# Gated cross-attention with experts on one core: float16 parts with a scale found on the chip, and two expert products that leave PSUM by another way

## What was changed

The second norm's transposed activations, the expert weights and the gate weights are held as two float16 parts and no longer as two float32r parts. The weights are scaled by a power of two before they are split. The power comes from the largest absolute weight: VectorE reduces it, TensorE transposes it, VectorE takes the exponent, TensorE spreads it over the partitions. The expert weights' power is taken back in the gate's factor `ffn_scale`, the gate's own in its first operation. The gate is computed untransposed, in twelve matmuls of 8 columns, so that ScalarE's copy and the two transposes go, and VectorE has one operation more (13 for 12). Of the eight expert products of a row (number i: half t = i % 2 of the tokens, experts 2c and 2c+1 with c = i // 2), numbers 2 and 3, that is experts 2 and 3, leave PSUM by ScalarE, multiplied by the gate's weight, to a tile `scaled`; GpSimd adds them to `bias_sum` in two operations. VectorE adds the other six.

```diff
+SCALED = (2, 3)
+ADDED = [i for i in range(PAIRS) if i not in SCALED]
-GATE_OPS = 12
+GATE_OPS = 13
-        we_hi, we_lo = sb("we_hi", [P, KC, E * D], F32R), sb("we_lo", [P, KC, E * D], F32R)
-        gw_hi, gw_lo = sb("gw_hi", [P, KC, P], F32R), sb("gw_lo", [P, KC, P], F32R)
+        we_hi, we_lo = sb("we_hi", [P, KC, E * D], F16), sb("we_lo", [P, KC, E * D], F16)
+        gw_hi, gw_lo = sb("gw_hi", [P, KC, E], F16), sb("gw_lo", [P, KC, E], F16)
-        x2T_hi, x2T_lo = sb("x2T_hi", [P, 2, KC, N], F32R), sb("x2T_lo", [P, 2, KC, N], F32R)
+        x2T_hi, x2T_lo = sb("x2T_hi", [P, 2, KC, N], F16), sb("x2T_lo", [P, 2, KC, N], F16)
...
 # GpSimd
+            def add_scaled(b, u):
+                pool.wait_ge(bias_copied, b + 1)
+                pool.wait_ge(expert_scaled, 4 * b + 4)
+                pool.tensor_tensor(bias_sum[:, u], bias_sum[:, u], scaled[:, 0], ALU.add).then_inc(scaled_added, 1)
+                pool.wait_ge(scaled_added, 2 * b + 1)
+                pool.tensor_tensor(bias_sum[:, u], bias_sum[:, u], scaled[:, 1], ALU.add).then_inc(scaled_added, 1)
             def add_biases(b, u):
-                pool.wait_ge(bias_copied, b + 1)
-                pool.wait_ge(expert_added, 16 * b + 16)
+                pool.wait_ge(scaled_added, 2 * b + 2)
+                pool.wait_ge(expert_added, 2 * len(ADDED) * (b + 1))
...
                 if has(s, -3):
+                    add_scaled(f, fu)
                     add_biases(f, fu)
                 if has(s, 0):
                     q_low(b)
 # ScalarE
-            def gateT_copy(b):
-                act.wait_ge(gateT_in_psum, b + 1)
-                at_least(act, gate_in_psum, b)
-                act.activation(gateT[:], G_GATE[0:E, 0:N], ACT.Identity, bias=gb_cols[:]).then_inc(gateT_done, 1)
+            def scale_expert(b, u, i, r):
+                t, c = i % T, i // T
+                act.wait_ge(expert_in_psum, 8 * b + i + 1)
+                act.wait_ge(gate_op, GATE_OPS * b + GATE_OPS)
+                at_least(act, scaled_added, 2 * b)
+                for j in range(2):
+                    act.activation(scaled[:, j, t, :], BANK[product_banks(r)[i]][:, j * D:(j + 1) * D], ACT.Copy,
+                                   scale=comb[:, u, t, 2 * c + j:2 * c + j + 1]).then_inc(expert_scaled, 1)
...
-                if s == 0:
+                if s == 1:
                     experts_high()
...
                     relus(m, 1)
+                if first:
+                    scale_expert(e, eu, 2, s - 2)
                 if has(s, 1) and s > 0:
                     first_norm(n, nu)
+                if first:
+                    scale_expert(e, eu, 3, s - 2)
 # TensorE
             def gate_scores(b, u):
-                mm = split_product(G_GATE[:, 0:N],
-                                   [(gw_hi[:, k, :], gw_lo[:, k, :], x2T_hi[:, u, k, :], x2T_lo[:, u, k, :])
-                                    for k in range(KC)])
-                mm.then_inc(gateT_in_psum, 1)
-            def gate_transposes(b):
-                pe.wait_ge(gateT_done, b + 1)
-                apart(pe)
                 for t in range(T):
-                    mm = pe.transpose(G_GATE[:, N + t * E:N + (t + 1) * E], gateT[:, t * P:(t + 1) * P], ident32[0:E, 0:E])
+                    rows = slice(t * P, (t + 1) * P)
+                    mm = split_product(G_GATE[:, t * E:(t + 1) * E],
+                                       [(x2T_hi[:, u, k, rows], x2T_lo[:, u, k, rows], gw_hi[:, k, :], gw_lo[:, k, :])
+                                        for k in range(KC)])
                 mm.then_inc(gate_in_psum, 1)
+            def largest_weight_transposed():
+                pe.wait_ge(w_amax_done, 2)
+                pe.transpose(BANK["e0"][0:2, 0:P], w_amax[:], ident32[:]).then_inc(w_amaxT_in_psum, 1)
+            def power_spread():
+                pe.wait_ge(w_top_done, 4)
+                pe.transpose(BANK["e1"][:, 0:2], w_spread[:], ident32[0:2, 0:2]).then_inc(w_spread_in_psum, 1)
 # VectorE
+            def largest_weights():                     # at the end of step 0
+                dve.wait_ge(we_loaded, 16 * KC)
+                dve.tensor_reduce(w_amax[:, 0:1], we_f[:].rearrange("p k n -> p (k n)"), AX.X, ALU.max, apply_absolute_value=True).then_inc(w_amax_done, 1)
+                dve.tensor_reduce(w_amax[:, 1:2], gw_f[:].rearrange("p k n -> p (k n)"), AX.X, ALU.max, apply_absolute_value=True).then_inc(w_amax_done, 1)
+            def power_of_largest():                    # four small operations, in step 1
...
+            def weight_scales():                       # three small operations, in step 1
...
+                    dve.scalar_tensor_tensor(out=we_lo[:, :, cols], in0=we_f[:, :, cols], scalar=w_scale[:, 0:1],
+                                             in1=we_hi[:, :, cols], op0=ALU.mult, op1=ALU.subtract).then_inc(we_lo_ready, 1)
...
                 if k == 1:
-                    ins = dve.tensor_scalar(gs[:], G_GATE[:, N:N + T * E].rearrange("p (t e) -> p t e", t=T), EPS, None,
-                                            ALU.max)
+                    ins = dve.scalar_tensor_tensor(out=graw[:], in0=G_GATE[:, 0:T * E].rearrange("p (t e) -> p t e", t=T),
+                                                   scalar=w_unscale[:, 1:2], in1=gb_rows[:].unsqueeze(1).to_broadcast([P, T, E]),
+                                                   op0=ALU.mult, op1=ALU.add)
                 elif k == 2:
+                    ins = dve.tensor_scalar(gs[:], graw[:], EPS, None, ALU.max)
...
                     add_mlp(m, mu, 0)
...
-                if first:
-                    add_expert(e_pair, e, eu, 2, 0, s - 2)
                 if mid:
                     second_norm_stats(m, mu, 0)
-                if first:
-                    add_expert(e_pair, e, eu, 2, 1, s - 2)
-                if mid:
                     add_mlp(m, mu, 1)
                     second_norm_stats(m, mu, 1)
                     second_norm_sums(m)
-                if first:
-                    add_expert(e_pair, e, eu, 3, 0, s - 2)
-                    add_expert(e_pair, e, eu, 3, 1, s - 2)
                 if mid:
                     second_norm(m, mu)
```

More of the change, by code:

```diff
@@ L51 @@
 QUAD = 32
-GATE_OPS = 12
+SCALED = (2, 3)
+ADDED = [i for i in range(PAIRS) if i not in SCALED]
+GATE_OPS = 13
+EXPONENT = 0x7F800000
+SMALLEST = 2.0 ** -100
+HEADROOM = 2.0 ** 10
 TIE = -1e-13
@@ L90, in gated_block @@
         b2g_rows = sb("b2g_rows", [P, D])
-        gb_cols = sb("gb_cols", [E, 1])
+        gb_rows = sb("gb_rows", [P, E])
+        w_amax, w_top, w_power = sb("w_amax", [P, 2]), sb("w_top", [2, 1]), sb("w_power", [2, 1])
+        w_spread = sb("w_spread", [2, P])
+        w_scale, w_unscale = sb("w_scale", [P, 2]), sb("w_unscale", [P, 2])
         b1_cols = sb("b1_cols", [P, HC])
@@ L137, in gated_block @@
         xn2 = sb("xn2", [P, T, D])
-        x2T_hi, x2T_lo = sb("x2T_hi", [P, 2, KC, N], F32R), sb("x2T_lo", [P, 2, KC, N], F32R)
-        gs, gshift, gexp, gcount, gfloor, gw = (
-            sb(n, [P, T, E]) for n in ("gs", "gshift", "gexp", "gcount", "gfloor", "gw"))
+        x2T_hi, x2T_lo = sb("x2T_hi", [P, 2, KC, N], F16), sb("x2T_lo", [P, 2, KC, N], F16)
+        graw, gs, gshift, gexp, gcount, gfloor, gw = (
+            sb(n, [P, T, E]) for n in ("graw", "gs", "gshift", "gexp", "gcount", "gfloor", "gw"))
         gdiff, gbeat = sb("gdiff", [P, T, E, E]), sb("gbeat", [P, T, E, E])
@@ L242, in product_banks, with evacuated @@
                     B - 1: ["t1", "e0", "e1", "s0", "s1", "t0", "t1", "e0"]}[r]
+        def evacuated(eng, b, i):
+            if i in SCALED:
+                at_least(eng, expert_scaled, 2 * len(SCALED) * b + 2 * SCALED.index(i) + 2)
+            else:
+                at_least(eng, expert_added, 2 * len(ADDED) * b + 2 * ADDED.index(i) + 2)
         def has(s, d):
@@ L475, in weights_high @@
                 act.wait_ge(w_loaded, 16 * WEIGHTS)
[L477 to L480, removed]
+                for hi, full in ((w1_hi, w1_f), (w2_hi, w2_f)):
                     act.activation(hi[:], full[:], ACT.Copy).then_inc(w_hi_ready, 1)
             def experts_high():
-                act.wait_ge(we_loaded, 16 * KC)
+                act.wait_ge(w_scale_done, 1)
                 for i in range(PARTS):
                     cols = slice(i * E * D // PARTS, (i + 1) * E * D // PARTS)
-                    act.activation(we_hi[:, :, cols], we_f[:, :, cols], ACT.Copy).then_inc(we_hi_ready, 1)
+                    act.activation(we_hi[:, :, cols], we_f[:, :, cols], ACT.Copy,
+                                   scale=w_scale[:, 0:1]).then_inc(we_hi_ready, 1)
+                act.activation(gw_hi[:], gw_f[:], ACT.Copy, scale=w_scale[:, 1:2]).then_inc(we_hi_ready, 1)
+                for i in (0, 2):
+                    rows = slice(i * QUAD, (i + 1) * QUAD)
+                    act.activation(eb_stack[rows], eb_f[rows], ACT.Copy, scale=w_scale[rows, 0:1]).then_inc(eb_hi_ready, 1)
             def xnT_high(b):
```

(74 more changed lines are left out.)

66 lines of the change are left out of this document (34 added, 32 removed).

## What the kernel has to compute

```python
def xattn(x, y, ...):                      # x is the layer norm of the input, y is 32 x 77 x 192
    q, k, v = x @ Wq + bq, y @ Wk + bk, y @ Wv + bv          # 16 heads of 16
    attn = softmax(q k^T / 4)
    h = relu(attn v @ W1 + b1)             # 256 -> 512
    return h @ W2 + b2
def ffn(x, gate_W, gate_b, expert_W, expert_b):
    scores = maximum(x @ gate_W + gate_b, 1e-4)
    p = softmax(scores);  mask = top 2 of 8
    w = maximum(p, 0.1) / total;  comb = where(mask, w, 0)
    y = einsum('bsd,edf->bsef', x, expert_W) + expert_b      # all eight experts
    return einsum('bsef,bse->bsf', y, comb) / 2
x = x + tanh(g_xattn) * xattn(layernorm(x), ctx, ...)
x = x + tanh(g_ffn) * ffn(layernorm(x), ...)
```

## The kernel as it stood

| | before |
|---|---|
| time, median of 3 runs | 1068.55 us (1068.26 to 1070.1) |
| the profiled execution | 1070.97 us, its span 1069.3 us |
| TensorE (PE) busy | 992.0 us, 93% of the span |
| VectorE (DVE) busy | 885.7 us, 83% |
| ScalarE (ACT) busy | 685.1 us, 64% |
| GpSimd (POOL) busy | 545.1 us, 51% |
| DVE addition of half an expert bank to acc, L1084 | 206.3 us for 433 in the longest group, 476 ns each |
| granted clock, 40 slices | 9668999999... (tenths), 9 or more from the fifth slice on |

### One profiled run, no edit

The page is one execution under the profiler, slowest core; times in us unless marked ns, Lnnn a source line. Parts: engine busy times, 40 slices in busy tenths (PEclk is TensorE's granted clock), DMA queues, the critical chain, the costliest instruction groups (busy, mean ns, idle before and its releaser), DMA issues.

```text
span 1069.3 us, 25725 instructions
## 1 busy us (share of the span) xinstructions
PE 992.0 (93%) x9280; PEld 833.3 (78%) x9280; DVE 885.7 (83%) x2221; ACT 685.1 (64%) x1421; POOL 545.1 (51%) x729
## 2 busy tenths in 40 slices
PE   2688999999999999999999999999999999999997
PEld 2467887888888787887888888878888887888875
DVE  4666888888888888888888898888888888888876
ACT  5555766766676766667676667667666767666650
POOL 5534555445555444556544555554456554445531
PEclk9668999999999999999999999999999999999999
DMA  6000000000000000000000000000000000000000
GB/s 195 13 14 1 24 24 14 24 23 21 14 23 24 14 23 24 19 17 23 14 23 23 23 12 23 23 14 23 24 21 14 24 23 14 23 12 12 11 11 20
DMA packets 17341, 24.58 MB, mean 23 GB/s; under 512 B 2670, under 2 KB 8768, under 8 KB 17216
## 3 DMA queue, kind: packets, MB, share of 16 engines
q1 hardware_dynamic: 17216, 22.93, 7.0%
HBM read 14.54 MB, written 8.39 MB: 21 GB/s over the span
## 4 chain that ended last, share of the span: by engine, by line
PE 62%; DVE 22%; issue 11%; POOL 3%; ACT 1%; POOLq 0%; ACTq 0%; DVEq 0%
PE g L675 21%; PE e L675 17%; DVE acc L1084 4%; PE t L855 4%; DVE p_lo L1068 4%; PE t L721 3%; PE s L806 3%; POOL rstd L341 2%; DVE comb L1232 2%; PE g L882 2%; DVE x L1168 1%; DVE xn L1184 1%; PE s L741 1%; PE g L817 1%; DVE o L1118 1%
## 5 line engine op out<-in xcount | busy, mean ns | idle before, releaser
L353 POOL TENSOR_TENSOR p_lo<-p_f,p_hi 77x512 f16<-77x512 f32 x160 | 186.1, 1171 | 232.8 <-ACT p_hi L521 232.8
L675 PE MATMUL e<-we_hi,x2T_lo 128*128 128x512 f32 x496 | 218.0, 439 | 0.0
L1084 DVE SCALAR_TENSOR_TENSOR acc<-e,comb,acc 128x256 f32<-128x256 f32 x433 | 206.3, 476 | 4.4 <-PE e L675 0.9
L675 PE MATMUL e<-we_hi,x2T_hi 128*128 128x512 f32 x496 | 197.2, 398 | 0.0
L675 PE MATMUL e<-we_lo,x2T_hi 128*128 128x512 f32 x496 | 197.1, 397 | 0.0
L520 ACT ACTIVATE p_f<-t 77x512 f32<-77x512 f32 x256 | 150.9, 589 | 37.5 <-PE t L721 33.8
L521 ACT ACTIVATE p_hi<-t 77x512 f16<-77x512 f32 x256 | 150.6, 588 | 0.0
L741 PEld LDWEIGHTS s<-v_hi,p_lo 77*128 77x128 f16 x1024 | 82.6, 96 | 54.5 <-issue 27.2
L741 PE MATMUL s<-v_hi,p_lo 77*128 77x17 f16 x1024 | 101.6, 173 | 21.9 <-DVE p_lo L1068 18.7
L1129 DVE TENSOR_REDUCE row_max<-s 128x6 f32<-128x462 f32 (+1 forms) x192 | 108.1, 578 | 11.4 <-PE s L806 11.3
L675 PEld LDWEIGHTS e<-we_hi,x2T_hi 128*128 128x128 f32 x496 | 93.5, 188 | 21.9
(11 more groups left out here) (175 smaller groups left out, 2935.4 us busy)
## 6 DMA issues: line engine op xcount, KB each, us to landing
x_sb<-in_x SPq DMA_DIRECT2D x32, 256.0 KB, 2.6
out<-acc SPq DMA_DIRECT2D x32, 256.0 KB, 2.1
we_f<-in_L_ffn_expert_W SPq DMA_DIRECT2D x2, 1024.0 KB, 8.1
y_sb<-in_ctx SPq DMA_DIRECT2D x32, 57.8 KB
w_f<-in_L_xattn_W SPq DMA_DIRECT2D x2, 512.0 KB
wq_f<-in_L_xattn_Wq SPq DMA_DIRECT2D x1, 256.0 KB
wkv_f<-in_L_xattn_Wk SPq DMA_DIRECT2D x1, 192.0 KB
wkv_f<-in_L_xattn_Wv SPq DMA_DIRECT2D x1, 192.0 KB
```

The source lines that it names most:

```text
L353: pool.tensor_tensor(p_lo[:, r].rearrange("m h n -> m (h n)"), p_f[:, r, :], p_hi[:, r].rearrange("m h n -> m (h n)"), ALU.subtract).then_ ...
L675: mm = pe.matmul(out_ap, a, c, start=(i == 0), stop=(i == n - 1))
L1084: dve.scalar_tensor_tensor(out=acc[:, u, t, :], in0=BANK[product_banks(r)[i]][:, j * D:(j + 1) * D], scalar=comb[:, u, t, 2 * c + j:2 * c ...
```

## Measured

Faster: a run takes 2.2% less time than it did.

| | before | after |
|---|---|---|
| time, median | 1069.32 us (4 runs, 1068.26 to 1072.17) | 1045.69 us (4 runs, 1044.22 to 1048.3) |
| ratio of the times | | 0.9775, 95% interval 0.9756 to 0.9794 |
| span of the profiled execution | 1069.3 us | 1043.4 us |
| PE / DVE busy us | 992.0 / 885.7 | 952.3 / 859.8 |
| ACT / POOL busy us | 685.1 / 545.1 | 718.2 / 624.8 |

The kernel became 2.25% faster, 23.6 us by the medians. The best single measure of it is the length of a step: the distance between the first transposes of x in two steps, on TensorE.

A forecast was written before the change was run, and what follows sets the result against it. The prediction took TensorE to bound most of a steady step. From 1068.5 us it took 28 us for 31 rows at 0.9 us and added 1 us for the start, 1041.5 us; it predicted 1041, between 1027 and 1056 us 8 times in 10.

The forecast's parts named there:

- the main cause: In the steady part TensorE, busy 30.88 of 32 us, bounds most of a step, so shorter matmuls can pay.
- what float16 saves TensorE: In the expert products, 0.015 to 0.02 us saved for each of 48 matmuls a row, 0.7 to 0.95 us.
- what the gate does: Gate matmuls and transposes on TensorE fall from 0.9 to perhaps 0.4 us; the 0.6 us wait for the transposed gate shrinks.
- the additions: VectorE loses four additions, 1.9 to 2.0 us a row, which only filled time when the norm's chain waited for TensorE or GpSimd.
- the start: In the first two steps, which wait a lot anyway, finding the scale should cost 0 to 3 us.
- That float16 does not halve the expert matmuls: Expert matmuls of 512 columns start 0.23 us apart in float32r; in float16 they would start 0.216 us apart.
- That not all of it reaches the end: Part of TensorE's saving is lost to waits for VectorE, at the second norm and around the gate and attention.
- the place where experts 3 and 4 save nothing: Between the MLP's last matmul and the second norm's transposes, shorter experts only lengthen TensorE's 0.6 us wait for VectorE.
- The step's sum of 0.9 us: Saving per row: 0.4 us in the stretch bound by TensorE plus 0.5 us around the gate.
- the two stretches counted: The stretch bound by TensorE, 0.4 us a row saved, and the one around the gate, 0.5 us.
- The total: Whole kernel: 0.9 us times 31 rows, about 28 us saved, less 1 us at the start, giving 1041.5 us.
- The way to a slower kernel: ScalarE's scaling and GpSimd's additions hold TensorE 0.8 us a step beyond its saving, about 1080 us; chance of slower 0.07.

## Afterwards

### Why the prediction was right

The time lay in the range, 1045.69 us against 1041 forecast, and the main cause was the one named. Two steps were mis-sized (what float16 saves TensorE, and what the gate does), and two had the wrong reason (the additions and the start). The steps one by one:

**The main cause.** The kernel went from 1069.32 to 1045.69 us mainly because TensorE, which bounds most of a steady step, has less to do there: the step fell from 31.42 to 30.50 us, which over 28 steps is 25.8 us. With the float16 parts alone the kernel took 1057.85 us and a step 30.87 us, so they give 0.55 us of the 0.92; computing the gate untransposed gives 0.31 to 0.32 us (with the gate alone put back the kernel took 1057.43 us, a step of 30.81 us); moving two expert products to ScalarE and GpSimd gives 0.05 us (with that alone undone, 1047.42 us and 30.55 us).

**That float16 does not halve the expert matmuls** held. The distance between the starts of two matmuls of 512 columns was 0.23 us with float32r and is 0.21 to 0.22 us with float16, where 0.216 was forecast.

**What TensorE saves by it, forecast as 0.7 to 0.95 us a row, was mis-sized.** It saved 1.2 us; the forecast counted the distances inside a product alone. Counted from the start of the matmul ahead of a product to the start of the one behind it, the eight expert products of a row take 12.4 us before and 11.2 us with float16 alone (mean of 24 steps, without the wait behind the last product). The distance inside a product fell as forecast, from 0.234 to 0.216 us, which for 48 matmuls is 0.86 us. The other 0.3 us lies at the edges of the products, most of it at their heads. There the distance from the first matmul to the second fell by 0.10 us, from 0.32 to 0.22, but half of that is given back in front: a float32r product starts sooner behind its predecessor, 0.056 us on average against 0.111. The timelines before and after show a product where nothing is won at the head, 0.42 and 0.41 us from the scores to the second matmul:

```profile
529.96 0.35 PE L806 MATMUL s<-k_block,qhT 128*128 128x462 f16 x1
529.99 0.56 PE L675 MATMUL e<-we_hi,x2T_lo 128*128 128x512 f32 x1
530.38 0.39 PE L675 MATMUL e<-we_lo,x2T_hi 128*128 128x512 f32 x1
```

```profile
520.54 0.35 PE L843 MATMUL s<-k_block,qhT 128*128 128x462 f16 x1
520.73 0.38 PE L709 MATMUL e<-we_hi,x2T_lo 128*128 128x512 f16 x1
520.95 0.38 PE L709 MATMUL e<-we_lo,x2T_hi 128*128 128x512 f16 x1
```

Weight loads of these matmuls took 188 to 190 ns before and 98 ns after:

```profile
L675 PEld LDWEIGHTS e<-we_hi,x2T_hi 128*128 128x128 f32 x496 | 93.5, 188 | 21.9
```

```profile
L709 PEld LDWEIGHTS e<-we_hi,x2T_hi 128*128 128x128 f16 x496 | 48.6, 98 | 59.3 <-issue 1.1
```

The first line is of the page before, the second of the page after (columns: busy us, mean ns, idle before). The Trainium skill, TensorE: Matmul & The Clock Gate, section Weight-path perf modes — Fast Weight Load (FWL) and DoubleRow, states that the fast weight load asks for 128 weights and a type other than FP32, with about 2x measured; the two rows agree, 188 to 98 ns. That the shorter load is what saves at the heads was not tried by itself.

**That not all of it reaches the end** held, and more was lost than forecast: float16 alone kept 0.55 us a step of 1.3 (1.2 in the expert products and 0.15 in the gate's six matmuls). The forecast had named the place where experts 3 and 4 save nothing, between the MLP's last matmul and the second norm's transposes. There the stretch is 5.13 us before and with float16 alone, while TensorE's wait for VectorE there grew from 0.6 to 0.8 us. The wait for VectorE's last `p_lo` grew from 0.54 to 0.74 us a step, and the gate's two transposes stand 0.12 us further behind the matmuls ahead of them. These are 0.55 us; the rest is in smaller pieces, as the 0.05 us of the MLP's second product.

**The gate** was forecast to save TensorE 0.5 us (0.9 to 0.4) and a part of VectorE's wait. It saved TensorE more than that and gave less. The twelve narrow matmuls start 0.025 us apart, 0.3 us in all; the six wide float32r ones took 0.8 us and the two transposes 0.2. VectorE's wait of 0.6 us for the gate is gone. But behind the shorter gate TensorE comes too early for the first `p_lo`: the matmuls that read it start 0.50 us behind the scores ahead of them in place of 0.22, and 0.14 us behind the end of `p_lo`. So 0.31 us a step are left. The added operation cost more than an operation of that size looks like: the maximum with the threshold read PSUM and took 174 ns, now it reads SBUF beside GpSimd's `p_lo` and takes 560 ns, until 0.03 us behind the end of that `p_lo`, and ScalarE waits 0.6 us for what follows it. Timeline of the kernel after:

```profile
510.26 1.16 POOL L371 TENSOR_TENSOR p_lo<-p_f,p_hi 77x512 f16<-77x512 f32 x1 [4.31 <-ACT p_hi L543]
...
510.63 0.22 DVE L1276 SCALAR_TENSOR_TENSOR graw<-g,w_unscale,gb_rows 128x16 f32<-128x16 f32 x1
510.89 0.56 DVE L1280 TENSOR_SCALAR gs<-graw 128x16 f32<-128x16 f32 x1
...
511.90 0.22 ACT L624 ACTIVATE gexp<-gshift 128x16 f32<-128x16 f32 x1 [0.57 <-DVE gshift L1284]
```

**That the four additions taken from VectorE buy nothing** was right in size beside the rest (0.05 us a step) and wrong in its reason. The forecast said that they only filled waits of the norm's chain. Two of them did: VectorE now waits 1.1 us for GpSimd's `rstd` in their place. But another delayed the MLP's second addition: with the additions moved alone, in the kernel before, that addition starts 0.22 us earlier in the step, and the step is 0.22 us shorter (1065.44 us). In the kernel after, most of this gain is taken back. GpSimd's 2.5 us of additions push its `v_lo` onto VectorE's `h_lo`, one of which then takes 0.88 us in place of 0.42, and the MLP's second product takes 3.04 us in place of 2.86. The same collision cost nothing where TensorE came to that product 0.9 us later.

**The step's sum of 0.9 us** came out as 0.92. Of the two stretches counted, the one around the gate and the attention, up to the first scores for the maximum, fell from 14.08 to 13.56 us, 0.52 where 0.5 was counted; the one bound by TensorE, from there to the MLP's second product, from 9.40 to 9.01 us, 0.39 where 0.4 was counted. What was not counted cancels: that product took 0.23 us more (2.81 to 3.04), and the rest of the step 0.24 us less (5.13 to 4.89).

**The start, forecast at 0 to 3 us for finding the scale**, took 3.1 us more than before, mostly for another reason. With a constant scale in place of the search the kernel took 1046.08 us, no less than after, and its start was shorter by 1.7 us at most: the search mostly fits into a wait that VectorE had anyway. With the constant scale and the splits of the expert weights in their old places it took 1040.31 us, its start was 3.1 us shorter again (105.7 us against 108.8, and 107.4 before), and step 1 was 36.1 us (39.6 with the constant scale alone, 40.1 after, 35.8 before). So the step that the forecast left out is the moving of the splits. The change had moved ScalarE's (4.29 us) ahead of the copy of the attention's output, and VectorE's last ones (2.3 us) between the two additions of the MLP.

**The total.** The forecast took 0.9 us times 31 rows, 28 us, less 1 us for the start. Measured are 25.8 us in 28 steady steps and 3.2 us behind them, where the last rows still have their expert products, 29.0 us together, less 3.1 us at the start. That makes the 25.9 us by which the spans of the two profiled executions differ; the medians are 23.6 us apart.

**The way to a slower kernel**, ScalarE's and GpSimd's new work holding TensorE up, did not come: ScalarE's copy of the query stack, behind the scaling of product 3, starts 0.93 us behind TensorE's first transpose of that stack, against 0.66 us before. Some of it did show, as the longer `h_lo`, at 0.18 us a step.

### What to carry to other kernels

Compare types by the distance between matmul starts that the kernel's own trace shows, and count a group from the start of the matmul ahead of it to the start of the one behind it: here float16 in place of float32r bought 8% a matmul inside a group, not a half, and half of what the first matmul seemed to gain was given back in front of it. Then follow the saving to the next wait: of 1.3 us that TensorE saved a row by float16, 0.55 reached the end. Work moved to GpSimd has to be placed by what VectorE reads from SBUF at that moment, and a collision that costs nothing can cost once TensorE is faster. One-time work is cheap in an idle stretch and dear between two operations of the first row's chain, so place it by the first steps' waits and not by the steady step's.

### What the runs showed of the hardware that I had not expected

Some VectorE operations that start beside a running GpSimd operation are not over before it is. With two inputs in SBUF, `p_lo` (77x512) takes 0.68 us alone and 1.33 to 1.45 us beside GpSimd's `k_block`, and ends 0.55 us behind it. The `h_lo` that starts during `v_lo` takes 0.88 us and ends 0.28 us behind it; the one that starts 0.17 us ahead of `v_lo` keeps its 0.41 us, and beside `rstd` of 2 elements `h_lo` keeps 0.42. For short operations the length varies and the end does not: `comb`, of 16 elements a partition, takes 0.72 us before and 0.58 us after, and ends 0.03 us behind the end of GpSimd's `p_lo` in both. So does the 16-element maximum from SBUF, with one tensor as input (0.56 us, and 0.17 us when it read PSUM). Operations with an input in PSUM kept their time: `oT_lo` (128x512) takes 0.69 us beside GpSimd's additions and `xnT_lo`, of that size, 0.68 us alone, and an addition to `acc` 0.48 us either way. The Trainium skill, GPSIMD Engine Reference, section Specifications, states that GpSimd shares its SBUF interfaces with VectorE, with contention for instructions with two SBUF inputs or in a 2-port mode. The trace agrees for `p_lo`, `h_lo` and `comb`, which have two SBUF inputs.

Both of TensorE's listed waits in a steady step have such an operation ahead of them, in the kernel before as after. Timelines of the kernel after:

```profile
518.36 1.25 POOL L425 TENSOR_TENSOR k_block<-own_head,khT 128x616 f16<-128x616 f16 x1
518.83 1.33 DVE L1137 TENSOR_TENSOR p_lo<-p_f,p_hi 77x512 f16<-77x512 f32 x1
...
535.18 1.27 POOL L364 TENSOR_TENSOR xb<-x_sb,b2g_rows 128x512 f32<-128x512 f32 x1
535.26 1.35 DVE L1254 TENSOR_SCALAR xn<-x,mv,rstd 128x256 f32<-128x256 f32 x1 [1.08 <-POOL rstd L359]
```

TensorE waits 0.8 us for this `p_lo`, which takes 0.65 us more than alone, and 0.6 us for the second norm, whose first half `xn` takes 1.35 us here and 0.40 us for the second half, with GpSimd idle. No run moved `k_block` or `xb`, so what that would give is open.

The start of the kernel does not have one length, nor quite the end. TensorE's granted clock changes between 2.4 and 1.2 GHz until 91 to 98 us, and not at the same moments in each execution: the kernel after with the old gate put back took 1054.5 and 1054.6 us with a mean granted clock of 0.986, and 1060.3 twice with 0.969. From there on it is 1.00 but for a fall or two in the last 50 us. So differences of a few us at the start need several executions. The steady step scatters less: within 0.05 us through the trace of the kernel after, though in both float16 kernels with the old gate one step of the trace is 0.3 to 0.4 us longer than the others.
